# Fp16 part pairs for q, k and the experts' gate and up weights, resident experts, and an fp32 down step

**Trace summary.** How to read it: one execution, slowest core, us unless ns; L and a number is a source line. 1 busy time by engine, 2 the same in 40 slices (tenths; PEclk the granted TensorE clock), 3 DMA queues, 4 the chain that set the end, 5 groups by cost and what they waited for, 6 DMA issues and landing times.

```text
span 961.9 us, 25882 instructions
## 1 busy us (share of the span) xinstructions
PE 911.3 (95%) x10266; PEld 756.8 (79%) x10266; DVE 716.3 (74%) x1791; ACT 705.0 (73%) x889; POOL 725.0 (75%) x456
## 2 busy tenths in 40 slices
PE   4899999999999999999999999999999888769997
PEld 3567888888888888888888888888888675449996
DVE  7797878797869786878797879787978356437665
ACT  4456888888888888788878897888788963125562
POOL 1566888988898888888988898889788967154442
PEclk9799999999999999999999999999999999779999
DMA  6130435444444445444532331324030306112214
GB/s 197 42 89 2 96 80 120 84 108 86 115 97 108 88 117 105 100 95 114 98 80 65 82 83 55 87 59 105 2 89 2 142 1 267 37 42 62 62 45 139
DMA packets 71910, 82.95 MB, mean 86 GB/s; under 512 B 8928, under 2 KB 56162, under 8 KB 69616
## 3 DMA queue, kind: packets, MB, share of 16 engines
q1 hardware_dynamic: 69520, 77.08, 32.9%
q0 software_dynamic: 2272, 4.22, 1.2%
HBM read 22.84 MB, written 25.20 MB: 50 GB/s over the span
## 4 chain that ended last, share of the span: by engine, by line
PE 85%; DVE 8%; issue 3%; ACT 2%; DMA 1%; SPq 0%; POOL 0%; POOLq 0%; DVEq 0%; ACTq 0%
PE bg L1280 14%; PE st L1355 13%; PE st L1356 12%; PE pv L1387 7%; PE pv L1389 7%; PE pv L1391 6%; PE bg L1270 3%; PE bg L1245 3%; PE bg L1246 2%; PE bg L1247 2%; DVE row_max L1073 2%; PE bg L1529 2%; PE bg L1290 2%; PE st L1368 2%; PE bg L1520 1%
## 5 line engine op out<-in xcount | busy, mean ns | idle before, releaser
L620 POOL TENSOR_TENSOR p_lo<-prob,p_hi 128x1024 f16<-128x1024 f32 x320 | 617.1, 1946 | 120.0 <-ACT p_hi L758 118.7
L757 ACT ACTIVATE prob<-st,p_bias 128x1024 f32<-128x1024 f32 x320 | 329.6, 1030 | 132.6 <-PE st L1356 96.8
L758 ACT ACTIVATE p_hi<-st,p_bias 128x1024 f16<-128x1024 f32 x320 | 327.7, 1024 | 0.0
L1073 DVE TENSOR_REDUCE row_max<-bg 128x1 f32<-128x512 f32 x384 | 255.2, 685 | 17.1 <-PE bg L1280 11.7
L1355 PE MATMUL st<-big 128*128 128x512 f32 (+3 forms) x640 | 241.9, 380 | 2.4 <-ACT p_hi L758 2.4
L1280 PE MATMUL bg<-big 128*128 128x512 f32 (+3 forms) x640 | 232.3, 390 | 4.6 <-DVE big L1054 1.4
L1387 PE MATMUL pv<-v_parts,p_hi 128*128 128x65 f16 x2176 | 235.1, 194 | 1.4 <-POOL p_lo L620 1.4
L1387 PEld LDWEIGHTS pv<-v_parts,p_hi 128*128 128x128 f16 x2176 | 200.1, 96 | 44.4 <-issue 31.2
L1389 PE MATMUL pv<-v_parts,p_hi 128*128 128x64 f16 x2176 | 233.8, 195 | 0.0
L1356 PE MATMUL st<-big 65*128 65x512 f32 (+3 forms) x640 | 232.3, 368 | 0.0
L1391 PE MATMUL pv<-v_parts,p_lo 128*128 128x65 f16 x2176 | 232.2, 192 | 0.0
(11 more groups left out here) (233 smaller groups left out, 1158.0 us busy)
## 6 DMA issues: line engine op xcount, KB each, us to landing
big<-big SPq DMA_DIRECT2D x192, 128.0 KB, 2.3
row_dram<-fill SPq DMA_DIRECT2D x8, 1290.0 KB, 10.0
big<-part_dram SPq DMA_DIRECT2D x8, 1088.0 KB, 7.3
big<-big SPq DMA_DIRECT2D x16, 512.0 KB, 4.3
part_dram<-stage_parts SPq DMA_DIRECT2D x32, 176.0 KB, 3.1
part_dram<-stage_parts SPq DMA_DIRECT2D x16, 192.0 KB, 2.8
stage_raw<-ffn_w SPq DMA_DIRECT2D x16, 176.0 KB, 3.3
v_parts<-row_dram SPq DMA_DIRECT2D x39, 64.5 KB
```

The lines of the kernel that those rows point to most:

```text
L620: nc.gpsimd.tensor_tensor(o, a, b, ALU.subtract).then_inc(p_lo_ready, 1)
L757: nc.scalar.activation(o32, src, ACT.Exp, bias=p_bias[:], scale=D ** -0.5)
L758: nc.scalar.activation(o16, src, ACT.Exp, bias=p_bias[:], scale=D ** -0.5).then_inc(exp_done, 1)
L1073: nc.vector.tensor_reduce(row_max[:, t, c:c + 1], bank, AX_X, ALU.max).then_inc(bg_drained, 1)
```

**Timings so far.**

| what | value |
|---|---|
| time, median of 3 runs | 967.18 us (966.95 to 969.72) |
| profiled execution, its own time | 963.67 us |
| its span | 961.9 us |
| mean granted TensorE clock | 0.979 of full speed |
| PE busy | 911.3 us (95%) |
| DVE / ACT / POOL busy | 716.3 / 705.0 / 725.0 us (74 / 73 / 75%) |
| DMA moved | 82.95 MB |

**Computes.**

```python
def attn(x, qkv_w, qkv_b, out_w, out_b):
    q, k, v = jnp.split(jnp.einsum('bse,ehd->bshd', x, qkv_w) + qkv_b, 3, axis=-1)
    logits = jnp.einsum('bqhd,bkhd->bhqk', q, k) / sqrt(64)
    probs = jax.nn.softmax(jnp.where(mask, logits, -large), axis=-1)
    return jnp.einsum('bqhd,hde->bqe', jnp.einsum('bhqk,bkhd->bqhd', probs, v), out_w) + out_b

def _ffn(x, gw, uw, dw):
    return jax.nn.silu(x @ gw.T) * (x @ uw.T) @ dw.T

x = x + attn(_layernorm(x), ...)
xf = _layernorm(x)
topw, topi = jax.lax.top_k(softmax(xf @ gate_w.T), 2)      # weights renormalised to sum to 1
x = x + _ffn(xf, shared...) + sum over the two chosen experts of topw * _ffn(xf, expert...)
```

**Change tried.** The q and k parts become fp16; the shift row becomes two fp16 rows, high and low, of the shift divided by 16384, against two rows that hold 16384, so the second contraction has 66 rows. The experts' gate and up weights are split into fp16 parts straight into a resident SBUF tensor, without the copy in DRAM and its reload. The down weights are loaded once, as fp32, behind the first transfers of head 1; the down step of a tile is three fp32 matmuls, with one ScalarE copy of the hidden tile in place of the high and low split on two engines.

```diff
-        big = sb("big", [P, EXPERTS * EW], F32R)
+        qk_parts = sb("qk_parts", [P, 8 * T], F16)
+        att_parts = sb("att_parts", [P, 2 * BLK], F32R)
         def part(k):
-            return big[:, k * T:(k + 1) * T]
+            return qk_parts[:, k * T:(k + 1) * T]
...
         junk = sb("junk", [P, BGRING, BLK], BF16)
-        stage_raw = sb("stage_raw", [P, FC * P], F32)
-        stage_parts = sb("stage_parts", [P, 2 * BLK], F32R)
-        stage_hi, stage_lo = stage_parts[:, 0:FC * P], stage_parts[:, BLK:BLK + FC * P]
+        stage_raw = sb("stage_raw", [P, F], F32)
+        experts = sb("experts", [P, EXPERTS, 4 * F], F16)
+        down_w = sb("down_w", [P, EXPERTS, FC * P], F32)
         stats = sb("stats", [P, NT, 6], F32)
...
         t_h32 = [tail[:, (2 + k) * F:(3 + k) * F] for k in range(2)]
-        t_y = [low_words[:, k * P:(k + 1) * P] for k in range(YRING)]
-        t_y_low = [high_words[:, k * P:(k + 1) * P] for k in range(2)]
-        t_h_hi = [split_flat[:, k * FC * P:(k + 1) * FC * P] for k in range(2)]
-        t_h_lo = [split_flat[:, (2 + k) * FC * P:(3 + k) * FC * P] for k in range(2)]
-
-        experts = big[:, 0:EXPERTS * EW].rearrange("p (e c) -> p e c", e=EXPERTS)
-        gu_hi = experts[:, :, 0:2 * F]
-        gu_lo = experts[:, :, 2 * F:4 * F]
-        down_parts = experts[:, :, 4 * F:EW].rearrange("p e (c k d) -> p e c k d", c=FC, k=2)
+        t_y = [p_words[:, EXPERTS * FC * P + k * P:EXPERTS * FC * P + (k + 1) * P] for k in range(YRING)]
+        t_hidden = [tail[:, 4 * F + k * FC * P:4 * F + (k + 1) * FC * P] for k in range(2)]
+
+        gu_hi, gu_lo = experts[:, :, 0:2 * F], experts[:, :, 2 * F:4 * F]
         gathered = [v_words[1][:, k * ROW:(k + 1) * ROW] for k in range(XRING)]
-        t_x_hi = [xn_hi[:, k * P:(k + 1) * P] for k in range(2)]
-        t_x_lo = [xn_hi[:, (2 + k) * P:(3 + k) * P] for k in range(2)]
-        y_rows = big[:, 0:2 * T].bitcast(F32).rearrange("p (t r d) -> p t r d", r=2, d=P)
+        t_x_hi = [part(0)[:, k * P:(k + 1) * P] for k in range(2)]
+        t_x_lo = [part(0)[:, (2 + k) * P:(3 + k) * P] for k in range(2)]
+        y_rows = qk_parts[:, 4 * T:8 * T].bitcast(F32).rearrange("p (t r d) -> p t r d", r=2, d=P)
         row_dram = nc.dram_tensor("row_dram", [CAP_ROWS, ROW], F32, kind="Internal").ap()
-        part_dram = nc.dram_tensor("part_dram", [EXPERTS, P, EW], F32, kind="Internal").ap()
         y_dram = nc.dram_tensor("y_dram", [2 * T, P], F32, kind="Internal").ap()
...
                     for rows in (slice(0, D), slice(D, P)):
-                        sp.dma_start(q_hihi[s][rows, blk(b)].bitcast(F32), k_lohi[s][0:D, blk(b)].bitcast(F32)
+                        sp.dma_start(q_hihi[s][rows, blk(b)], k_lohi[s][0:D, blk(b)]
                                      ).then_inc(q_hi_landed[b], 16)
...
                     sp.wait_ge(bg_drained, drained(("qk", h, b)))
-                    sp.dma_start(k_lohi[s][0:D, blk(b)].bitcast(F32), q_lo_shift[s][D:P, blk(b)].bitcast(F32)
+                    sp.dma_start(k_lohi[s][0:D, blk(b)], q_lo_shift[s][D:P, blk(b)]
                                  ).then_inc(k_lo_landed[b], 16)
...
                     copy_k_lo(b - 1)
-                sp.dma_start(k_hi_one[s][0:D, :].bitcast(F32), k_lohi[s][D:P, :].bitcast(F32)).then_inc(k_hi_landed, 16)
+                sp.dma_start(k_hi_one[s][0:D, :], k_lohi[s][D:P, :]).then_inc(k_hi_landed, 16)
                 copy_k_lo(NB - 1)
...
                     staging(2 * (h - 1 - STAGE_FROM) + 1)
+                if h == STAGE_FROM:
+                    sp.dma_start(down_w[:], ffn_w[0:EXPERTS, :, 2 * FC * P:3 * FC * P].rearrange("e p c -> p e c")
+                                 ).then_inc(down_landed, 16)
                 if 2 <= h < 2 + FILLS:
...
                 sp.wait_ge(bg_drained, drained(("shift", h)))
-                sp.dma_start(q_lo_shift[s][D:D + 1, :].bitcast(F32),
-                             shift_row[:, :].bitcast(F32)).then_inc(shift_landed, 16)
+                for r in range(2):
+                    sp.dma_start(q_lo_shift[s][D + r:D + r + 1, :], shift_row[:, r, :]).then_inc(shift_landed, 16)
...
                 sp.wait_ge(bg_drained, drained(("shift", 0, b)))
-                sp.dma_start(q_lo_shift[0][D:D + 1, blk(b)].bitcast(F32),
-                             shift_row[4 * b:4 * b + 4, :].bitcast(F32)).then_inc(shift_landed, 16)
+                for r in range(2):
+                    sp.dma_start(q_lo_shift[0][D + r:D + r + 1, blk(b)], shift_row[4 * b:4 * b + 4, r, :]
+                                 ).then_inc(shift_landed, 16)
...
-                if k > len(STAGED):
-                    return
-                if k:
-                    e, j = STAGED[k - 1]
-                    w = stage_width(j)
-                    sp.wait_ge(stage_lo_ready, k)
-                    for low, source in enumerate((stage_hi, stage_lo)):
-                        sp.dma_start(part_place(e, j, low), part_shape(source[:, 0:w].bitcast(F32), j)
-                                     ).then_inc(stage_stored, 16)
                 if k < len(STAGED):
                     e, j = STAGED[k]
-                    sp.dma_start(stage_raw[:, 0:stage_width(j)], ffn_w[e, :, j * FC * P:j * FC * P + stage_width(j)]
-                                 ).then_inc(stage_landed, 16)
+                    wait(sp, stage_lo_ready, k)
+                    sp.dma_start(stage_raw[:], ffn_w[e, :, j * FC * P:j * FC * P + F]).then_inc(stage_landed, 16)
...
-            def expert_weights(e):
-                sp.dma_start(experts[:, e, :].bitcast(F32), part_dram[e, :, :]).then_inc(e_landed[e], 16)
-
-            sp.wait_ge(stage_stored, 32 * len(STAGED))
-            sp.wait_ge(st_ready, (H - 1) * NG + 1)
-            for e in range(3):
-                expert_weights(e)
-            sp.wait_ge(st_ready, H * NG)
-            for e in range(3, EXPERTS):
-                expert_weights(e)
             for i in range(TILES):
...
                 e, j = STAGED[k]
-                w = stage_width(j)
                 pool.wait_ge(stage_hi_ready, k + 1)
-                nc.gpsimd.tensor_tensor(stage_lo[:, 0:w], stage_raw[:, 0:w], stage_hi[:, 0:w], ALU.subtract
-                                        ).then_inc(stage_lo_ready, 1)
+                nc.gpsimd.tensor_tensor(gu_lo[:, e, j * F:(j + 1) * F], stage_raw[:], gu_hi[:, e, j * F:(j + 1) * F],
+                                        ALU.subtract).then_inc(stage_lo_ready, 1)
...
                 e, j = STAGED[k]
-                w = stage_width(j)
                 act.wait_ge(stage_landed, 16 * (k + 1))
-                wait(act, stage_stored, 32 * k)
-                nc.scalar.copy(stage_hi[:, 0:w], stage_raw[:, 0:w]).then_inc(stage_hi_ready, 1)
+                nc.scalar.copy(gu_hi[:, e, j * F:(j + 1) * F], stage_raw[:]).then_inc(stage_hi_ready, 1)
...
-            def tile_h_hi(i):
+            def tile_hidden(i):
                 act.wait_ge(t_turned, i + 1)
                 wait(act, t_down_done, i - 1)
-                nc.scalar.copy(t_h_hi[i % 2], bg[:, i % 2, 0:FC * P]).then_inc(t_h_hi_ready, 1)
-
-            def tile_y_low(i):
-                act.wait_ge(t_down_done, i + 1)
-                wait(act, t_y_ready, i - 1)
-                nc.scalar.copy(t_y_low[i % 2], t_y_bank[:, P:2 * P]).then_inc(t_y_low_ready, 1)
+                nc.scalar.copy(t_hidden[i % 2], bg[:, i % 2, 0:FC * P]).then_inc(t_hidden_ready, 1)
...
                 elif task[0] == "shift":
-                    wait(dve, shift_landed, 16 * (shifts(*task[1:]) - 1))
-                    nc.vector.tensor_copy(shift_row[:], bank[0:NT, 0:P]).then_inc(bg_drained, 1)
+                    wait(dve, shift_landed, 32 * (shifts(*task[1:]) - 1))
+                    nc.vector.tensor_scalar(shift_row[:, 0], bank[0:NT, 0:P], 1.0 / SHIFT_UNIT, None, ALU.mult
+                                            ).then_inc(shift_high, 1)
+                    dve.wait_ge(shift_high, shifts(*task[1:]))
+                    nc.vector.scalar_tensor_tensor(out=shift_row[:, 1], in0=bank[0:NT, 0:P], scalar=1.0 / SHIFT_UNIT,
+                                                   in1=shift_row[:, 0], op0=ALU.mult, op1=ALU.subtract
+                                                   ).then_inc(bg_drained, 1)
                 elif task[0] == "att_t":
...
             for s in range(2):
-                nc.vector.memset(k_hi_one[s][D:D + 1, :].bitcast(F32), 1.0).then_inc(one_rows, 1)
+                nc.vector.memset(k_hi_one[s][D:D + 2, :], SHIFT_UNIT).then_inc(one_rows, 1)
             first_norm()
...
-            def tile_h_lo(i):
-                dve.wait_ge(t_h_hi_ready, i + 1)
-                nc.vector.tensor_tensor(t_h_lo[i % 2], bg[:, i % 2, 0:FC * P], t_h_hi[i % 2], ALU.subtract
-                                        ).then_inc(t_h_lo_ready, 1)
-
             def tile_y(i):
-                dve.wait_ge(t_y_low_ready, i + 1)
+                dve.wait_ge(t_down_done, i + 1)
```

(62 more changed lines are left out.)

**Forecast.** TensorE was taken to set the end where the change acts, mostly the heads. 967 less 38 (heads), 17 (expert tiles) and 4 (shared down matmul's wait), plus 2 (load), gave 910 us, 8 times in 10 between 880 and 940.

**Outcome.** The edit saved 4.0% of the run time.

| | before | after |
|---|---|---|
| time, median | 967.48 us (966.95 to 969.72, 4 runs) | 927.56 us (924.34 to 929.90, 4 runs) |
| profiled execution, its own time | 963.67 us | 927.27 us |
| its span | 961.9 us | 925.5 us |
| PE busy | 911.3 us | 862.5 us |
| PEld busy | 756.8 us | 595.1 us |

The ratio is 0.9603, 95% interval 0.9574 to 0.9633: 4% faster. Of 36.4 us less span, 31.0 lie in the heads, 3.3 between them and the tiles, 1.2 from the last tile on, 0.5 in the tiles and 0.4 ahead of the heads. The five stretches in the table are read from the starts of TensorE's matmuls.

A forecast was written before the change was run, and what follows sets the result against it.

The forecast's parts named there:

- the forecast for the heads: In the sixteen heads: cheaper score and maximum matmuls save 26 and 12 us, 38 us, against perhaps 2 us for a load.
- TensorE is the limit in the heads: From 60 to 800 us TensorE is busy 729.25 of 740 us, so matmul cost there is what the kernel pays.
- 0.08 us less after each narrow product, once for each of 320 groups, 26 us: In the heads: the slow start of the first wide matmul after narrow fp16 products vanishes, 0.08 us each, 26 us.
- Half of 0.015 us in each of 1,600 matmuls, 12 us: In the heads: 512 columns approach 0.213 us from 0.23; half of up to 0.015 us each comes back, 12 us.
- ScalarE and GpSimd leave 15% of room, so most of it is seen: In the heads: softmax work on both engines is untouched with some 15% room, so most of 38 us shows.
- 17 us in the expert tiles: In 39 expert tiles: a cheaper down step saves 0.35 us and the gate switch 0.08 us each, 17 us.
- 0.08 us at the switch to the gate matmuls: In each expert tile: the switch to the gate matmuls gets 0.08 us cheaper, part of 0.43 us a tile.
- 4 us from the wait in the shared block: At the shared down matmul: without the experts' weight transfer from DRAM, 4 us of its 6.17 us wait come back.
- 2 us for the 1.5 MB load before a shift: Ahead of the last shift of head 0: a 1.5 MB load costs perhaps 2 us.
- The rival, less clock for denser fp16 work: In the heads: a tenth of 740 us at half speed adds 74 us, ending near 984 us; chance of slower 0.04.

**Why the prediction was right on the total, and where its steps missed.**

The forecast was 910 us with a range of 880 to 940; the kernel took 927.56. The direction and the cause of most of the gain held. Of the 57 us forecast 40 came. The main cause of the outcome is that the score and maximum matmuls of the heads became cheaper in fp16: with q, k and the shift rows in fp16 alone, all else as before, the kernel took 930.37 us against 963.04 on the same chip, and the stretch of the heads, from the first to the last product with v, fell from 755.4 to 724.2 us, as with the whole change (724.4). That the forecast for the heads (38 us, less 2 for a load) came near the measured 31 is in part luck: of its two terms one was 9 us too high and the other 17 too low, and a loss of 15 us was not in it.

**TensorE is the limit in the heads.** It held before the change: with each of VectorE's maxima taken over half of the columns in the kernel before, the heads stayed at 755.6 us. After the change it holds only in part, as the next points show.

**0.08 us less after each narrow product, once for each of 320 groups, 26 us.** The price was right, the count was not. The start-to-start time of the first wide matmul after the narrow products went from 0.31 to 0.22 us at 512 columns, but only 170 of the score and maximum matmuls stood in that place; they got 15 us shorter. Other runs of wide matmuls begin with the q and k projections, still fp32r, whose first one takes 0.32 us in both kernels (81 times). And 73 score or maximum matmuls stand behind a plain fp32 matmul or transpose. There the wide one went from 0.32 to 0.22 us as well, but the one ahead of it, which had taken 0.03 us from its start to the next, now takes 0.11: 7.4 us gained and 5.9 lost. Together that is 17 us. The weight loads changed beside it: 192 ns for 128 fp32r columns, 98 ns for fp16. The Trainium skill, "TensorE: Matmul & The Clock Gate", section "Weight-path perf modes — Fast Weight Load (FWL) and DoubleRow", says that the fast load is on when there are 128 weights and the input is not fp32, and puts its measured gain at about 2 times; the two rows agree with the factor. That the load is what made the first matmul slow was not tried apart.

**Half of 0.015 us in each of 1,600 matmuls, 12 us.** Too low. The heads are 31.0 us shorter although 15 us of new waits (below) lie in them, so the matmuls themselves gave 46 us; the distances from each score or maximum matmul to the next start, waits among them, fell from 417.0 to 371.9 us. Less the 17 us above, 29 us are the faster pace: a 512-column matmul went from 0.23 or 0.24 to 0.22 us. The second one of a score tile at 128 columns, which a bf16 mask matmul follows, went from 0.12 to 0.06 us, while the first one of the tile took 0.06 in both kernels; so that gain too may lie in the change from one type to another; it was not tried apart.

**ScalarE and GpSimd leave 15% of room, so most of it is seen.** This step failed, in the engine that it did not name. TensorE's waits grew in the heads from 25.9 to 40.8 us: 15 of 46 us were given back. A wait is counted here where a start-to-start distance exceeds, by over 0.045 us, the median of its kind, which is the same use, shape and kind of matmul ahead of it. Sorted by the kind of the matmul behind it as well, the waits grow from 22.1 to 33.4 us, so the 15 us are good to some 4. VectorE, busy 81% of the window, empties the three PSUM banks into which the maxima are computed. With its reductions cut to half the columns the changed kernel's heads fell from 724.4 to 713.9 us and the waits to 30.2 us; the same cut on the kernel before changed nothing there (755.4 and 755.6 us). A mean of 15% room says little where three banks must be emptied in order.

**17 us in the expert tiles.** This step failed. A tile (mean of the last 32) went from 2.10 to 2.06 us, and the stretch from the first gate matmul of the first tile to that of the last went from 89.9 to 89.4 us (87.4 in a second profile of the same kernel). The term was mis-sized: the down step was put at 0.39 us or less and takes 0.71 in the median tile, against 0.73 before. The error lay in a row that I had: eight matmuls of 128 columns in fp32 in 1.05 us are four matmuls of the program, each run as two instructions. Three fp32 matmuls are six instructions of 0.11 us, where three fp16 matmuls of that shape, in a kernel that left the precision out, took 0.06 us each. The other part of the term, 0.08 us at the switch to the gate matmuls, came: the six gate and up matmuls went from 1.01 to 0.90 us. But the transpose ahead of the down step went from 0.03 to 0.11 us, as in the heads, and took most of it back.

Nor was there room for the rest. With the down step as a single fp16 pass a tile still took 1.93 us, since TensorE's own sequencer came next; without the register load of the expert's number and the addresses worked out from it the median tile fell to 1.51 us, though the mean only to 1.85. So even a down step cheaper than the one forecast gave 0.17 us a tile against the kernel before, 6.6 us in all.

**4 us from the wait in the shared block.** Not shown. The wait of 6.17 us became 3.52 us after the change and 4.95 us in a second profile of the same kernel. But it was also 2.65 us in the kernel that still reloads the experts from DRAM, 3.17 us in the kernel before with halved maxima, which reloads them too, and 0.51 to 4.93 us in three further kernels without the reload. So it doesn't go with the reload. The stretch around it took 47.2 to 49.2 us in three profiles with the reload and 45.9 to 48.2 in five without it. What makes the wait long or short stays open.

**2 us for the 1.5 MB load before a shift.** About right. The load of the down weights is issued at 66.0 us, right ahead of the transfers of a shift row, and at 74.1 us a score matmul has waited 1.3 us for that row. All five kernels with the load have this wait, of 1.0 to 2.0 us, and none of the three without it, among them the one with q, k and the shift rows in fp16 alone.

**The clock.** The rival, less clock for denser fp16 work, did not come: the granted clock is 1.00 (2.4 GHz) in the heads before and after, with one stretch of 3.4 us at 1.2 GHz in the last head of either kernel.

**What to carry to other kernels.**

Before pricing an fp32 matmul, compare the count of a profile row with the count in the program: a plain fp32 matmul ran as two instructions here, and three of them at 128 columns cost what six fp32r ones of up to 256 columns had cost. When the type of a matmul changes, read the distance of the one ahead of it too: a part of what the one gained, the other lost. When TensorE's work in a pipelined loop shrinks by a twentieth, look at the engine that empties its PSUM banks as well as at those that are busiest; halving its work on both kernels shows at once whether it has become a limit. And in a loop whose operands are addressed by a register, look whether the sequencer has room before the matmuls are made cheaper: with a down step of 0.17 us of work in place of 0.71 the tile gained 0.13 us here.

**What was not expected of the hardware.**

- fp16 was faster per column than fp32r even in long runs: 0.22 us for 512 columns against 0.23 to 0.24, with the same clock granted.
- The last plain fp32 matmul or transpose ahead of an fp32r one took 0.03 us from start to start, and 0.11 us ahead of an fp16 one; the wide matmul behind it took 0.32 and 0.22 us. The two together went only from 0.34 to 0.33 us.
- With register-addressed weights a tile of 13 matmul instructions took 1.93 us (mean); with fixed addresses the median was 1.51 us for the same matmuls. In return single tiles of up to 3.3 us appeared, whose cause stays open, and the mean was 1.85 us.
- The stretches outside the heads differed by 1 to 2.4 us between the two profiles of the changed kernel, while the heads repeated within 0.3 us.
